# ScalarE's square root of the head norms moved within a step, and a wait for weight stores moved behind w_down's loads

### What does this kernel compute?

```python
xn = layernorm(x)
# layer 0, attention: softmax over a head's 64 x 64 scores, summed over the sequence
q, k, v = xn @ wn_q.T, xn @ wn_k.T, xn @ wn_v.T        # wn: rows divided by their norms
q, k = mp_normalize(q, head), mp_normalize(k, head)     # x / (1e-4 + norm / 8), 16 heads of 64
attn = softmax(einsum('bnsh,bnsk->bnhk', q, k / sqrt(S)), -1)
s = mp_linear(einsum('bnhk,bnsk->bnsh', attn, v), w_o)
s = (xn * 0.5 + s * 0.5) / sqrt(0.5)
# layer 0, feed-forward: fp4(.) rounds blocks of 16 to a grid of 8 magnitudes
h = silu(fp4(xn) @ fp4(w_gate).T) * (fp4(xn) @ fp4(w_up).T)
x = x + s * silu(fp4(h) @ fp4(w_down).T)
# layer 1: causal attention with 16 heads, and x @ sign(weight).T as the feed-forward part
```

### Which lines change?

`qk_rt_act(e, j + 1)` moves up in ScalarE's step: ahead of `ln_xn_act` and of the copies of transposed weights. Its wait for VectorE's sum of squares moves with it. SyncE's wait for all 40 stores of layer 1's weights leaves the end of `p0_sp`, and stands in `a_sp` ahead of the loads of w_g and w_u, which write to memory that those stores read.

```diff
@@ p0_sp
                 x_sp(e, k + 3)
-        for z in range(2):
-            e.wait_ge(cv_st[z], 16 * 20)
@@ p0_act
             if k + 2 < NP:
                 ln_sum_act(e, k + 2)
+            qk_rt_act(e, j + 1)
             if k + 1 < NP:
                 ln_xn_act(e, k + 1)
             if SIDE_AT[k] < 22:
@@
                 tr_act(e, "o", j - 3)
-            qk_rt_act(e, j + 1)
             qk_evac_act(e, j + 2)
@@ a_sp
                     for z in range(2):
                         e.wait_ge(w4_st[z], slot((20, 42)[i] + z))
                     e.wait_ge(m_ps, 64)
+                    for z in range(2):
+                        e.wait_ge(cv_st[z], 16 * 20)
                 cs = slice(2 * I_FFN * q, 2 * I_FFN * q + 2 * I_FFN)
```

### What does the profiler show before the change?

How to read it: one execution, slowest core, us unless ns; L and a number is a source line. 1 busy time by engine, 2 the same in 40 slices (tenths; PEclk the granted TensorE clock), 3 DMA queues, 4 the chain that set the end, 5 groups by cost and what they waited for, 6 DMA issues and landing times.

```text
span 3232.1 us, 49087 instructions; the slowest of 8 cores (3203.9 to 3232.1 us)
## 1 busy us (share of the span) xinstructions
PE 2739.7 (85%) x15310; PEld 1219.6 (38%) x15310; DVE 2075.7 (64%) x3155; ACT 1771.1 (55%) x2388; POOL 313.3 (10%) x544
## 2 busy tenths in 40 slices
PE   2378667667668899999999998899999999999996
PEld 1234333223233444444444444333333333333332
DVE  7887777869998777877778777443342326434323
ACT  5688768543222244444444444246676764567784
POOL 0000111000110000000000000221111112111100
PEclk9687777778888999999999999999999999999998
DMA  7445466355755112122121223645555536654564
GB/s 230 146 153 166 158 217 210 105 168 198 283 197 184 33 60 75 56 76 71 64 76 56 76 69 118 197 124 139 136 136 149 129 99 186 199 132 123 150 174 147
DMA packets 328930, 441.62 MB, mean 137 GB/s; under 512 B 216156, under 2 KB 226396, under 8 KB 326502
## 3 DMA queue, kind: packets, MB, share of 16 engines
q1 hardware_dynamic: 282918, 284.82, 31.3%
q0 software_dynamic: 45760, 153.65, 13.4%
HBM read 284.78 MB, written 153.62 MB: 136 GB/s over the span
## 4 chain that ended last, share of the span: by engine, by line
PE 56%; issue 20%; DVE 11%; ACT 6%; DMA 5%; SPq 0%; DVEq 0%; ACTq 0%; POOL 0%; POOLq 0%
PE ps_o L1811 9%; PE ps_u L1408 8%; PE ps_o L1415 8%; PE ps_s L1430 7%; PE ps_u L1632 6%; PE ps_u L1647 6%; PE ps_s L1793 6%; DVE mem L440 3%; PE ps_u L1889 3%; PE ps_s L531 2%; DMA mem<-x_in 2%; DVE mem L438 1%; DVE mem L420 1%; ACT mem L1823 1%; DVE front_small L829 1%
## 5 line engine op out<-in xcount | busy, mean ns | idle before, releaser
L1823 ACT ACTIVATE mem<-ps_s,front_small 128x1024 bf16<-128x1024 f32 (+3 forms) x640 | 591.8, 991 | 285.1 <-PE ps_s L1793 282.7
L531 PE MATMUL ps_s<-identb_sb,mem 128*128 128x128 bf16 x1776 | 170.0, 252 | 245.0 <-DVE mem L440 154.8
L1408 PE MATMUL ps_u<-mem 128*128 128x512 bf16 (+1 forms) x1536 | 340.5, 365 | 1.5 <-ACT mem L1245 1.5
L1430 PE MATMUL ps_s<-mem 128*128 128x512 bf16 x1408 | 340.2, 385 | 0.0
L1415 PE MATMUL ps_o<-mem 128*128 128x512 bf16 (+1 forms) x1536 | 337.6, 363 | 2.8 <-DVE mem L1545 2.8
L1507 ACT ACTIVATE mem<-ps_u 128x512 f32<-128x512 f32 x192 | 107.7, 562 | 381.2 <-PE ps_u L1408 239.4
L1632 PE MATMUL ps_u<-mem 128*128 128x512 bf16 x1024 | 244.2, 386 | 11.4 <-DVE mem L1659 11.3
L1545 DVE TENSOR_TENSOR mem<-mem,ps_o 128x512 f32<-128x512 f32 x192 | 123.1, 642 | 201.4 <-PE ps_o L1415 120.4
L1811 PE MATMUL ps_o<-mem 128*64 128x512 bf16 (+3 forms) x1280 | 239.6, 370 | 14.7 <-DVE mem L1853 6.9
L531 PEld LDWEIGHTS ps_s<-identb_sb,mem 128*128 128x128 bf16 x1776 | 135.9, 113 | 298.7 <-issue 282.1
L420 DVE TENSOR_REDUCE mem<-mem 128x64 f32<-128x1024 f32 (+1 forms) x156 | 214.8, 1418 | 41.2 <-DMA mem<-w_down 25.5
(11 more groups left out here) (176 smaller groups left out, 3875.3 us busy)
## 6 DMA issues: line engine op xcount, KB each, us to landing
mem<-x_in SPq DMA_DIRECT2D x64, 512.0 KB, 4.2
mem<-x_in SPq DMA_DIRECT2D x16, 1024.0 KB, 10.2
s_tm<-mem POOLq DMA_DIRECT2D x32, 512.0 KB, 8.0
mem<-s_tm SPq DMA_DIRECT2D x32, 512.0 KB, 5.6
x<-mem POOLq DMA_DIRECT2D x32, 512.0 KB, 7.3
g<-mem POOLq DMA_DIRECT2D x32, 512.0 KB, 3.3
mem<-x SPq DMA_DIRECT2D x32, 512.0 KB, 5.8
mem<-g SPq DMA_DIRECT2D x32, 512.0 KB, 6.8
```

The source lines that it names most:

```text
L531: mm = e.transpose(ps[:, 128 * b:128 * b + 128], x[:, 128 * b:128 * b + 128], identb)
L1408: mm = e.matmul(grp(pb[n % 2][:, 0:nw], 128), xT[:, 128 * ec:128 * ec + 128], gu_cols(w_g, ec, si), start=(ec == 0), stop=(ec == EC - 1))
L1430: mm = e.matmul(grp(pb[4 + half], 128), f_hT[d % 2][:, 128 * ic:128 * ic + 128], w_d.rearrange("p (c i r) -> p c i r", i=IC, r=128)[:, 4 * ...
L1823: e.activation(grp(PT[t % 3], 512)[:, :, 0:w], grp(ps_s[t % 2], 512)[:, :, 0:w], AF.Exp, bias=b_sh[:, 8 * C + p:8 * C + p + 1], scale=0.12 ...
```

### What were the times without the change?

| | |
|---|---|
| median of 3 executions | 3239.43 us (3231.13 to 3245.49) |
| profiled execution | 3233.6 us, span of its slowest core 3232.1 us |
| spans of the 8 cores | 3203.9 to 3232.1 us |
| PE / DVE / ACT busy | 85% / 64% / 55% of the span |
| DVE busy in 700:1000 us, per 50 us | 50.00, 49.99, 49.72, 49.99, 49.99, 49.99 us |
| DVE busy in 600:650 and 650:700 us | 35.32 and 25.20 us |
| DVE L844 waiting for ACT L835, 200:600 us | 68.7 us in 12 waits, the longest 8.8 us |

### What did the forecast say?

VectorE, busy without a gap from about 700 to 1015 us, was taken as the bound, so entering that stretch earlier moves everything behind it. The terms 21.4 - 2 + 1.5, about 21 us, gave 3219 us, range 3207 to 3233 us.

### Did it help?

Run time went down by 0.73%.

The kernel with the change takes 3212.73 us (median of 4 executions, 3209.84 to 3215.54), and the kernel before beside it 3235.28 us (3230.76 to 3245.49): the ratio is 0.9927, with a 95% interval of 0.9903 to 0.9951. That is 22.6 us less. Some executions of any of these kernels run some per cent slower, with a lower granted clock on one die or both; the ratios, and the medians from here on, leave those out.

What follows compares the result with a forecast made beforehand.

Steps and rivals of the forecast that it cites:

- the load: w_down's piece 25, loaded without waiting for the weight stores: 21.4 us gained, 682.8 minus 661.4.
- the next load: Piece 26, still behind the last weight copy and four other loads: 2 us of VectorE waiting, subtracted from the gain.
- the square root: ScalarE's root moved earlier in the front: 1 to 2 us over 16 steps, as VectorE then waits for squares.
- VectorE's idle time in front of w_down's piece 25: Until 674.5 us VectorE idles 25.54 us; without the store wait the piece has landed by 648.9 us.
- the gain carries to the end: VectorE is busy without a gap from about 700 to 1015 us, so entering earlier moves everything behind it.
- wait for the softmax's exponential: After half of piece 25, VectorE arrives at 657.3 us and waits some 4 us for ScalarE, until 661.4 us.
- feared stop of ScalarE ahead of xn: ScalarE waits for VectorE's sum: 1.2 us in each of 16 steps, giving 3239 us; within 0.5% had chance 0.28.

Runs made afterwards that it cites:

- a second comparison: The whole change measured again against the kernel before, on the same chip as its parts: ratio 0.9938 (0.9916 to 0.9960), 20.1 us less.

### Why was the prediction right, and which term of it was off?

3219 us were predicted, 16 us under the median of before that was measured beside the change (3235.28 us) and 20 us under the one known ahead (3239.43 us), as the sum of 21.4 us for the load, 2 us back for the next load, and 1.5 us for the square root. The measured gain is 22.6 us (interval 16 to 31 us), and 20.1 us in a second comparison (interval 13 to 27 us). The term for the next load was mis-sized, and that the total came so close is in part luck: the stages of the traces account for only 16 to 18 us.

**The main cause is VectorE's idle time in front of w_down's piece 25, and it was named.** VectorE rounds w_down in eight pieces, 22 to 29, each loaded by SyncE. SyncE held the load of piece 25 behind a wait for 40 stores that the load has nothing to do with; VectorE stood idle for 25.54 us shortly ahead of a stretch of 300 us in which it has next to no gap. Waits of the SyncE queue before, 595 to 690 us, core 1 (L888 is the wait for the stores):

```profile
SPq L888 <- DMA wlo<-mem: 62.7, 2, 58.5
```

With this wait alone moved the kernel took 0.9951 of the time before, 15.9 us less (interval 8 to 23 us), and the time from VectorE's memset in the last front step to stage a shrank from 158.1 to 143.5 us in the median of the cores. The load was issued at 596.3 us instead of 663.5 us on the slowest cores of the two. The Trainium skill says in "DMA: Bandwidth & Descriptors", section "Anatomy of one DMA — SWDGE (gpsimd) path", that a wait on a semaphore is held by the issuing sequencer before dispatch, and not by the DMA engines. The trace agrees for SyncE's queue, since the load moved by 67 us with only that wait moved, where the memset in the last front step started only 7 us apart on these cores (606.0 and 598.8 us).

**That the gain carries to the end was right.** It was argued from VectorE's full rows up to 1015 us. Stage a, the stage behind, took 234.3 us before and 234.4 us after, and the feed-forward stage 967.5 and 966.9 us. The median span of a core fell by 16.3 us. That is near the 14.3 us between memset and stage a and the 1.8 us of the root together, but not made of these two alone: the median start of stage a moved by 18.5 us (758.2 to 739.7 us), as other front steps differ between executions too.

**The wait for the softmax's exponential was right in kind and nearly in size.** ScalarE's exponential is the next thing that VectorE needs, halfway through piece 25. Some 4 us of waiting for it were forecast; it is 5.2 us on the slowest core and 3.2 to 5.4 us on the eight.

**The load of piece 26 was mis-sized.** It is w_down's next piece, and SyncE issues its load behind two loads of x and two of the transposed xn for stage a. 2 us of waiting for it were allowed. It was 4.5 us on the slowest core and up to 6.1 us on others. Its issue time was forecast well enough (some 4.5 us earlier; it was 6.9 us, at 660.59 us, 2 us of them from an earlier end of the front), but it landed only 16.3 us after its issue. The forecast 2 us leave some 12.5 us from issue to landing. The trace of before already spoke against them: there the same load, behind the same four others, landed 18.3 us after its issue at 667.51 us on the slowest core (14.1 to 18.4 us on the eight), which cost nothing because VectorE came to it only at 694.83 us. The median of w_down's eight loads was 7.9 us. The load stands behind 1.5 MB for stage a; stores of another queue run beside it (24.9% of the 16 engines' time between 655 and 680 us), and which part of the 16.3 us is theirs was not separated.

The Trainium skill has in "DMA: Bandwidth & Descriptors", section "Queues, rings and completion order", that an SDMA engine takes its descriptors in ring order. The trace agrees: the four loads ahead landed at 663.2, 665.8, 670.2 and 672.4 us, then this one at 676.9 us, then those issued behind it. With this load issued ahead of those four, and some 16 us earlier, it landed in 5.7 to 6.5 us, no core waited for it, and the time from memset to stage a fell to 139.1 us. With the two waits at their measured size, 25.5 - 5.2 - 4.5 = 15.8 us instead of the 19.4 us of the forecast came from the load.

**The square root was right in kind, and in size as far as it can be read.** VectorE waited 71.3 us for it between 160 and 600 us, and the forecast was that this wait turns into one for the next tile's squares, with 1 to 2 us gained over 16 steps at about 0.12 us each. With the root alone moved the one wait fell by 54.7 us to 16.6 us, the other rose by 49.6 us to 58.4 us, and the seven front steps that do not wait for x lost 1.8 us together (195.36 to 193.51 us). Two of them lost the forecast 0.1 us, four 0.2 to 0.3 us and one 0.6 us, so that the gain of such a step was on average twice the forecast; the six steps that wait for x scatter too much to be read. The time is 3.9 us less with an interval of 14 less to 6 more, which by itself does not tell the root's share from nothing. The feared stop of ScalarE ahead of xn did not cost time: none of the seven steps got longer, and ScalarE's wait for VectorE's sums was 20.4 us before and 18.8 us with the whole change.

The parts that the traces show come to 16 to 18 us; the times of the slowest core say 20.1 and 22.6 us. The 16 to 18 us lie inside both intervals, and the difference is not explained by anything found. Spans and mean granted TensorE clocks of the profiled executions, before and then after:

```profile
core 1: 3232.1 us, clock 0.930
die 0 (median of its cores): 3223.7 us, clock 0.934
die 1 (median of its cores): 3215.9 us, clock 0.938
```

```profile
core 5: 3211.3 us, clock 0.941
die 0 (median of its cores): 3201.1 us, clock 0.942
die 1 (median of its cores): 3203.4 us, clock 0.935
```

The slowest cores differ by 20.8 us, the medians of the dies by 22.6 and 12.5 us: single cores scatter by as much as the terms in question.

### What carries over to other kernels?

A wait in a queue that issues in program order holds every load behind it; it belongs right ahead of the transfer that needs it, and the price of a wrong place is read from the first wait of the engine that is then busy without a gap. When a long idle time is removed, look for the second-latest thing that the engine needs and for the next load in the same queue, and subtract both: here they took 9.7 of 25.5 us. Take the time of that next load from its own row, in its place behind the others (18.3 us before), and not from what such loads take alone. And a large total of waits in front of one instruction is worth little if the instruction right behind it waits for something else: 71.3 us of it gave 1.8 us in the seven steps that can be read.

### What did the runs show that was not expected?

A load of 1408 KB that was issued behind four others, 1.5 MB together, took 16.3 us to land after the change and 18.3 us before, about twice the 7.9 us in the median of w_down's eight loads; before, no engine waited for it, so that no list of waits showed it. The front steps that wait for a tile of x took 183.0 us in sum before and 178.4 us with only SyncE's wait moved, though nothing about them had changed, so that a change of 3 us there is not to be read from one profile. The seven steps without such a wait repeated to 0.1 us between kernels with the root in the same place.
